# A relational graph layer: weights halved behind the sort, counting in smaller pieces, message pairs on ScalarE, whole products ahead of the edge stages

## The chip, the cores and the metric

The kernel runs on one core of a Trainium2 chip. The metric is the device time of one execution in microseconds (us); lower is better. TensorE is called PE, VectorE DVE, ScalarE ACT, GpSimd POOL, and SyncE, which issues most of the transfers, SP.

## The reference, cut to what matters

```python
h = jnp.maximum(_layernorm(x, axis=-1), 0.0)           # x: 50000 x 256
seg = dst * 8 + edge_type                              # 12500 edges, dst sorted, 8 types
sums = segment_sum(h[src], seg, 50000 * 8)
cnt = segment_sum(ones, seg, 50000 * 8)
mean = (sums / maximum(cnt, 1.0)).reshape(50000, 8, 256)
out = einsum('nri,rio->no', mean, W) + h @ W_root + bias
return x + relu(out)
```

Each node is normalised and multiplied by `W_root`; each edge adds its source's normalised row times the matrix of its type, divided by the number of edges with the same target and type. All of it is fp32.

## The kernel before

The 50000 rows are taken in 98 steps of 512 rows (four tiles of 128). Two tiles make a pair, and a pair is a job. A job on a pair goes through the engines like this: DVE takes the statistics (`bn`, L655) two steps ahead and makes the scale and the shift from them (`scales`, L663 and L665), with a square root by ACT between (`deviations`, L548). ACT normalises two jobs ahead (`norm`, L560). PE transposes (`turn`, L1041). ACT copies the transposed pair out of PSUM (`evacuate`, L568). PE multiplies (`product`, L1084, or L1067 for an edge job). DVE applies the relu and adds the input (`finish`, L897). SP stores the step and loads the step nine ahead.

A product is done in one of two ways. In a *split* job ACT's copy is the rounded half `hT_a`, DVE takes the remainder `hT_b` (`split`, L887), and PE runs twelve matmuls: `hT_a` with `wr_a`, `hT_a` with `wr_b`, `hT_b` with `wr_a`. In a *whole* job PE multiplies the unsplit fp32 pair by the unsplit weights, and DVE does nothing for it. `SPLIT` says which pairs of which stage are split. Edge jobs are always split. The bias enters PSUM in one of two ways as well: ACT copies it in ahead of the job (`seed`, L588, for the pairs that `SEEDED` names), or PE adds it with one bf16 matmul (L1073).

The steps run through seven stages, and node rows are worked on in all of them:

- PRE, 4 steps: DVE works out each edge's place in an order by type (`first_tasks`, two to a step, among them `places` with L714 and L715). The weights of the types arrive in `w_sb`, which lies in the same memory as `gs`. In step 1 ACT rounds them to `w_a` in `WPARTS` parts (`round_weights`, L597) and POOL subtracts, giving `w_b` (L462). In program order this is ahead of all of POOL's other work on the edges.
- SORT, 10 steps: POOL (L469) and at times DVE (L745) make one-hot rows, DVE makes one-hot tiles (`one_hot_tiles`, L746), PE multiplies them (`permute`, L1030); the sum is the sorted list of sources.
- LINK, 6 steps: DVE hands over the list (L754), and POOL begins to gather source rows with indirect transfers (L475), six tiles to a step of MSG, into a ring of five slots in `gs`.
- MSG, 18 steps with the jobs E D E D E: E is an edge pair, D a node pair. The products of E go back into `gs`; ACT copies the pairs that `COPIED` names (`take_message`, L593, one job later), DVE the others (L901). SP stores a step's messages once all three are there (`edges_done`), which also frees the slot for POOL. At the end of a step DVE does one of `msg_tasks`, which count the edges of equal target and type: scans over 100 x 1024 elements in both directions (L805, L808), joins between blocks, the reciprocal (L851 to L854). PE turns a few small tiles for them (`turn_ends`, `turn_carries`, `turn_weights`) behind its third job.
- BRIDGE, 4 steps: POOL waits for the last stored messages and gathers them by target (L489).
- AGG, 25 steps with the jobs E D E D: PE adds the weighted messages of a block to a target's product (`join`, L1097), with a row carried from block to block (L579, L926).
- ROOT, 31 steps of nodes only, while POOL scatters the targets' rows (L532).

Statistics for an edge step are large: in the last two steps of LINK DVE takes five pairs for a step of MSG, in the last two of BRIDGE four for one of AGG. Within a step of MSG they are spread over the first four jobs by this line, with `pieces` running over the pairs of two steps ahead:

```python
many = 2 if i == (0 if st.kind == AGG else 3) else 1
bn(far, [q for _, q in zip(range(many), pieces)])
```

All orders are fixed in the program; an engine takes its instructions in that order and waits where a semaphore says so.

Of the kernel before, what the change touches and what calls it, by code (L numbers as in the profile page):

```python
# [37 lines left out]
COPIED = (0, 1)  # L38

WPARTS = 4  # L40

SEEDED = {PRE: (), SORT: (0, 1), LINK: (0, 1), MSG: (1,), BRIDGE: (0, 1), AGG: (0, 1), ROOT: (1,)}
# [46 lines left out]
class Plan:  # L89

    def __init__(self, n, f, e, r):
# [15 lines left out]
        for st in self.steps:  # L107
            st.jobs, count = [], [0, 0]
            for c in ORDER.get(st.kind, "DD"):
# [3 lines left out]
                halves = not is_dense or pair in SPLIT[st.kind]  # L113
# [15 lines left out]
def build(nc, x, src, dst, etype, W, W_root, bias, out):  # L129
# [15 lines left out]
    with ctx:  # L145
# [206 lines left out]
        def edges_done(eng, st):  # L352

            if st.kind == MSG:
                eng.wait_ge(fin_c, max(j.c for j in st.jobs if j.copied) + 1)
            eng.wait_ge(fin_e, max(j.e for j in st.jobs if not j.dense and not j.copied) + 1)
# [12 lines left out]
        def _(sp):  # L369
# [66 lines left out]
        def _(pool):  # L436
# [34 lines left out]

# [66 lines left out]
        def _(act):  # L538
# [66 lines left out]
            for st in pl.steps:  # L605
# [4 lines left out]
                for i, j in enumerate(st.jobs):  # L610
# [9 lines left out]
                    if st.s == 1:  # L620
                        for c in (2 * i, 2 * i + 1):
                            round_weights(c)
                    if i == 0 and after_edges and st.kind in EDGES:
                        deviations(nxt)
                if far and st.kind not in EDGES:
                    deviations(far)

        @block.vector
        def _(dve):
# [174 lines left out]
            def forward_runs():  # L804
                link(V.tensor_tensor_scan(rank[:, 0:FLAT], notfirst[:, 0:FLAT], onehot[:, 0:FLAT], 0.0, ALU.mult, ALU.add))  # L805

            def backward_runs():
                link(V.tensor_tensor_scan(back[:, ::-1], notfirst[:, FLAT + 1:0:-1], onehot[:, ::-1], 0.0,  # L808
                                          ALU.mult, ALU.add))
# [8 lines left out]
            def join_blocks():  # L818
                from_pe()
                link(V.tensor_copy(link_row[:, :, :].rearrange("r c b -> r (c b)"), psP[0:R, 0:4 * BLOCKS]))  # L820
                link(V.memset(carry_row[:, :, :], 0.0))
                tl, hd, jn, wh = (link_row[:, c, :] for c in range(4))
                fa, fc, ga, gc, cf, cb = (carry_row[:, c, :] for c in range(6))
# [4 lines left out]
                link(V.tensor_tensor(gc[:, 0:B - 1], jn[:, 1:B], hd[:, 1:B], ALU.mult))  # L828
                link(V.tensor_tensor_scan(cf, fa, fc, 0.0, ALU.mult, ALU.add))
                to_pe(V.tensor_tensor_scan(cb[:, ::-1], ga[:, ::-1], gc[:, ::-1], 0.0, ALU.mult, ALU.add))  # L830

            def forward_joined():
# [3 lines left out]
                forward_runs()  # L836

            def backward_joined():
# [5 lines left out]
                backward_runs()  # L844

            def own_counts():
                link(V.tensor_tensor(rank[:, 0:FLAT], rank[:, 0:FLAT], back[:, 0:FLAT], ALU.add))
                link(V.tensor_tensor(rank[:, 0:FLAT], rank[:, 0:FLAT], onehot[:, 0:FLAT], ALU.mult))

            def weights():  # L850
                link(V.tensor_reduce(roww[:, :], by_type(rank).rearrange("b r j -> b j r"), AX_X, ALU.add))  # L851
# [10 lines left out]
            def steps_needed():  # L862
                link(V.tensor_copy(need_i[:, 0, :], need[:, 0, :]))
                link(V.tensor_scalar(need_i[:, 1, :], need_i[:, 0, :], 9, None, ALU.arith_shift_right))
                link(V.tensor_scalar(need[:, 0, :], need[:, 0, :], float(LASTROW), None, ALU.is_ge))
# [5 lines left out]
            msg_tasks = {0: take_destinations, 1: destination_rows, 2: destination_columns, 3: same_rows,  # L871
# [285 lines left out]
```

## Time and profile before

| what | value |
|---|---|
| median of 3 runs | 724.07 us (722.88 to 725.06) |
| profiled execution | 723.6 us, of which 721.8 us are the span of the trace |
| PE busy | 669.0 us (93%) |
| DVE busy | 654.3 us (91%) |
| ACT busy | 603.8 us (84%) |
| POOL busy | 463.6 us (64%) |
| mean granted clock of PE | 0.986 of full speed |

The span runs from the first to the last instruction. Busy time of one engine overlaps that of the others, so the shares don't add up; how they stand in each stage is in the rows below.

### The profile page before, as it was taken

To read this page: it belongs to the slowest core of one execution; us is meant where nothing else is said; L and a number is where in the kernel's file an instruction comes from. 1 tells how busy PE (TensorE), PEld (TensorE's weight loads), DVE (VectorE), ACT (ScalarE), POOL (GpSimd) and SP (SyncE) were. 2 spreads that over 40 slices of the span, in tenths; PEclk is the share of its full clock that TensorE was granted. 3 is DMA by queue.
4 is the path that set the end of the run, shared out by engine and by line. 5 is a ranking of instruction groups with operands and counts; after the bars stand their busy time and mean duration, and the time that the engine had idled before them with its cause. 6 is when DMAs were issued, how large, how long until landed. Compare 5 with 4: busy or idle time off the path is not lost.

```text
span 721.8 us, 16666 instructions
## 1 busy us (share of the span) xinstructions
PE 669.0 (93%) x5255; PEld 642.0 (89%) x5255; DVE 654.3 (91%) x1398; ACT 603.8 (84%) x1279; POOL 463.6 (64%) x523
## 2 busy tenths in 40 slices
PE   4689999799998989998999999999999999999990
PEld 3579999799998989997999999999999999999990
DVE  6999999899999999879999999999999889999980
ACT  4566689799998889998888889888888889999980
POOL 2669927746777777406777777777777777752221
PEclk9999999999999999999999999999999999999996
DMA  6644559878888788958877787778776679998741
GB/s 214 264 164 155 176 175 298 308 246 269 277 272 279 252 274 229 332 194 294 267 247 233 241 239 248 244 235 253 245 234 241 238 240 361 359 356 297 255 172 51
DMA packets 68617, 179.16 MB, mean 248 GB/s; under 512 B 10461, under 2 KB 27256, under 8 KB 68534
## 3 DMA queue, kind: packets, MB, share of 16 engines
q1 hardware_dynamic: 48582, 125.53, 50.3%
q0 software_dynamic: 19536, 51.79, 23.5%
q8 instruction: 46, 0.75, 0.4%
q10 hardware_dynamic: 416, 0.79, 0.3%
q14 instruction: 37, 0.30, 0.1%
HBM read 101.08 MB, written 78.56 MB: 249 GB/s over the span
## 4 chain that ended last, share of the span: by engine, by line
PE 70%; DVE 22%; issue 3%; ACT 2%; DMA 1%; POOL 0%; SPq 0%; POOLq 0%; DVEq 0%; ACTq 0%
PE psO L1084 39%; PE psT L1041 14%; PE psO L1067 7%; DVE raw L655 6%; PE psO L1097 6%; DVE xr L897 4%; DVE tiles L746 3%; DVE hT_b L887 3%; PE psO L1073 3%; DMA xr<-in_x_dram 1%; ACT h L560 1%; DVE back L808 1%; DVE rank L805 1%; PE psR L1030 1%; ACT hT_a L568 1%
## 5 line engine op out<-in xcount | busy, mean ns | idle before, releaser
L560 ACT ACTIVATE h<-xr,nmean,rstd 128x256 f32<-128x256 f32 x392 | 212.4, 591 | 33.1 <-DVE nmean L665 32.4
L887 DVE TENSOR_TENSOR hT_b<-psT,hT_a 128x512 fp32r<-128x512 f32 x282 | 192.1, 681 | 24.6 <-ACT hT_a L568 23.4
L1041 PE MATMUL psT<-ident,h 128*128 128x128 f32 x1200 | 182.1, 275 | 12.9 <-ACT h L560 12.8
L568 ACT ACTIVATE hT_a<-psT 128x512 fp32r<-128x512 f32 x282 | 165.8, 588 | 21.3 <-PE psT L1041 18.3
L1084 PE MATMUL psO<-wr_a,hT_a 128*128 128x256 f32 x912 | 174.2, 313 | 0.0
L1041 PEld LDWEIGHTS psT<-ident,h 128*128 128x128 f32 x1200 | 143.6, 142 | 25.1 <-issue 10.2
L1084 PE MATMUL psO<-wr_a,hT_b 128*128 128x256 f32 x912 | 148.5, 285 | 15.2 <-DVE hT_b L887 15.0
L475 POOL DMA_INDIRECT gs<-in_x_dram,gidx x108 | 108.7, 1006 | 57.5 <-issue 31.4
L1084 PE MATMUL psO<-wr_b,hT_a 128*128 128x256 f32 x912 | 145.6, 282 | 0.0
L532 POOL DMA_INDIRECT out_dram<-orow,oidx x99 | 97.6, 986 | 74.0 <-SPq L408 40.2
L1084 PEld LDWEIGHTS psO<-wr_a,hT_b 128*128 128x128 f32 x912 | 124.8, 191 | 18.7 <-DVE hT_b L887 18.4
L897 DVE SCALAR_TENSOR_TENSOR xr<-psO,xr 128x512 f32<-128x512 f32 x196 | 133.7, 682 | 4.0 <-PE psO L1084 2.7
L1084 PEld LDWEIGHTS psO<-wr_a,hT_a 128*128 128x128 f32 x912 | 130.5, 190 | 4.3 <-ACT hT_a L568 0.2
L655 DVE BATCH_NORM_STATS2 raw<-xr 128x6 f32<-128x512 f32 x196 | 130.2, 698 | 2.8 <-DMA xr<-in_x_dram 2.7
L489 POOL DMA_INDIRECT gs<-msgs,midx x100 | 94.8, 948 | 58.1 <-issue 29.6
L1084 PEld LDWEIGHTS psO<-wr_b,hT_a 128*128 128x128 f32 x912 | 124.2, 189 | 0.0
L481 POOL DMA_INDIRECT orow<-in_x_dram,gidx x100 | 94.7, 947 | 30.5 <-issue 29.9
L588 ACT ACTIVATE psO<-bias_two 128x512 f32<-128x512 f32 x139 | 82.9, 596 | 0.0
L560 ACT ACTIVATE h<-orow,nmean,rstd 128x256 f32<-128x256 f32 x100 | 54.4, 592 | 16.5 <-DVE nmean L671 16.5
L1097 PE MATMUL psO<-gs,smat 128*128 128x256 f32 x200 | 59.4, 378 | 0.9 <-DVE gs L926 0.9
L560 ACT ACTIVATE h<-gs,nmean,rstd 128x256 f32<-128x256 f32 x108 | 58.6, 593 | 0.2 <-DVE nmean L665 0.2
L469 POOL TENSOR_SCALAR lanes<-iota_f,coll 128x128 f32<-128x128 f32 x90 | 52.9, 608 | 7.0 <-DVE coll L735 7.0
(177 smaller groups left out, 784.6 us busy)
## 6 DMA issues: line engine op xcount, KB each, us to landing
out_dram<-xr SPq DMA_DIRECT2D x98, 512.0 KB, 3.5
xr<-in_x_dram SPq DMA_DIRECT2D x97, 512.0 KB, 5.9
msgs<-gs SPq DMA_DIRECT2D x18, 768.0 KB, 4.5
smat<-dsts SPq DMA_DIRECT2D x25, 256.0 KB, 5.8
gs<-in_L_gnn_W_dram SPq DMA_DIRECT2D x2, 1024.0 KB, 11.3
gs<-in_x_dram,gidx POOLq DMA_INDIRECT x108
orow<-in_x_dram,gidx POOLq DMA_INDIRECT x100, 4.1
gs<-msgs,midx POOLq DMA_INDIRECT x100, 5.0
```

The lines of the kernel that those rows point to most:

```text
L475: G.indirect_dma_start(out=gs[:, st.gx + k, :], out_offset=None, in_=x[:, :], in_offset=bass.IndirectOffsetOnAxis(ap=gidx[:, c:c + 1], axi ...
L481: G.indirect_dma_start(out=orow[:, place(b), :], out_offset=None, in_=x[:, :], in_offset=bass.IndirectOffsetOnAxis(ap=gidx[:, TILES + b:TI ...
L489: G.indirect_dma_start(out=gs[:, st.gm + k, :], out_offset=None, in_=msgs[:, :], in_offset=bass.IndirectOffsetOnAxis(ap=midx[:, c:c + 1], ...
L532: G.indirect_dma_start(out=out[:, :], out_offset=bass.IndirectOffsetOnAxis(ap=oidx[:, b:b + 1], axis=0), in_=orow[:, place(b), :], in_offs ...
L560: ins = A.activation(h[j.n % 2][:, c, :], rows1, ACT.Relu, scale=rstd[u][:, t:t + 1], bias=nmean[u][:, t:t + 1])
L568: A.activation(into[j.n % 2][:, :, :], psT[j.n % 2][:, :, :], ACT.Copy).then_inc(hT_ready, 1)
L655: ins = V.bn_stats(raw[st.s % 2][:, 2 * q:2 * q + 2, :].rearrange("p t c -> p (t c)"), rows2.rearrange("p t f -> p f t"))
L887: V.tensor_tensor(hT_b[j.n % 2][:, :, :], psT[j.n % 2][:, :, :], hT_a[j.n % 2][:, :, :].bitcast(F32), ALU.subtract).then_inc(hb_ready, 1)
L897: V.scalar_tensor_tensor(out=rows2, in0=psO[v][:, :, :], scalar=0.0, in1=rows2, op0=ALU.max, op1=ALU.add).then_inc(fin_d, 1)
L1041: ins = nc.tensor.transpose(psT[j.n % 2][:, t * KC + k, :], h[j.n % 2][:, t, k * P:(k + 1) * P], ident[:, :])
L1084: ins = MM(psO[v][:, t, :], left[u][:, t * KC + k, :], right[:, k, :], start=False, stop=(not j.agg and i == len(terms) - 1 and t == 1 and ...
L1097: MM(psO[j.n % PSLOTS][:, c, :], smat[st.nth % 2][:, b % ATILES, :], gs[:, st.gm + b % ATILES, :], start=False, stop=True, skip_group_chec ...
```

## The change

The weights are rounded by ACT in eight parts, one at the end of each of the first eight steps of SORT, and POOL subtracts them behind its last one-hot row. The loads of x for steps 4 and 5 go ahead of the weights'. All three message pairs of a step are copied by ACT, and no node job of MSG is seeded: PE adds the bias there. In steps 18 and 19 (the last two of LINK) and 40 and 41 (the last two of BRIDGE) no job is split; all eight are whole. In MSG the statistics are taken as 2, 1, 2 pairs behind the first three jobs instead of 1, 1, 1, 2. The counting tasks are cut: each scan and the reduction in halves, and each piece is bound to a step and to a job of it.

```diff
-COPIED = (0, 1)
-WPARTS = 4
-SEEDED = {PRE: (), SORT: (0, 1), LINK: (0, 1), MSG: (1,), BRIDGE: (0, 1), AGG: (0, 1), ROOT: (1,)}
+COPIED = (0, 1, 2)
+WPARTS = 8
+SEEDED = {PRE: (), SORT: (0, 1), LINK: (0, 1), MSG: (), BRIDGE: (0, 1), AGG: (0, 1), ROOT: (1,)}
...
+            whole = st.kind in (LINK, BRIDGE) and st.s + 2 >= self.first[st.kind + 1]
...
-                halves = not is_dense or pair in SPLIT[st.kind]
+                halves = not is_dense or pair in SPLIT[st.kind] and not whole
...
-            for s in range(2, 4):
+            for s in range(2, 5):
                 load_x(s)
             for t in range(2):
                 sp.dma_start(bias_two[:, t, :], b1.broadcast_to([P, F])).then_inc(s_btwo, 16)
+            load_x(5)
             for k in range(KC):
                 sp.dma_start(w_sb[:, k * R * F:(k + 1) * R * F].rearrange("p (r o) -> p r o", r=R),
                              W[:, k * P:(k + 1) * P, :].rearrange("r p o -> p r o")).then_inc(s_w, 16)
-            for s in range(4, XRING):
+            for s in range(6, XRING):
                 load_x(s)
...
-            for c in range(WPARTS):
-                pool.wait_ge(s_rounded, c + 1)
-                G.tensor_tensor(w_b[:, part(c)], w_sb[:, part(c)], w_a[:, part(c)].bitcast(F32),
-                                ALU.subtract).then_inc(s_halved, 1)
-
             pool.wait_ge(s_cols, 1)
             for b in range(BLOCKS):
                 if not lanes_on_dve(b // BATCH):
                     wait(pool, s_perm, b + 1 - RING)
                     G.tensor_scalar(lanes[:, b % RING, :], iota_f[:, :], coll[:, b:b + 1], None,
                                     ALU.is_equal).then_inc(s_lane, 1)
+
+            for c in range(WPARTS):
+                pool.wait_ge(s_rounded, c + 1)
+                G.tensor_tensor(w_b[:, part(c)], w_sb[:, part(c)], w_a[:, part(c)].bitcast(F32),
+                                ALU.subtract).then_inc(s_halved, 1)
...
-                    if st.s == 1:
-                        for c in (2 * i, 2 * i + 1):
-                            round_weights(c)
...
+                if st.kind == SORT and st.nth < WPARTS:
+                    round_weights(st.nth)
...
-                            many = 2 if i == (0 if st.kind == AGG else 3) else 1
+                            many = 2 if i == 0 or i == 2 else 1
...
-                        if last and st.kind == MSG and st.nth in msg_tasks:
-                            msg_tasks[st.nth]()
+                        if st.kind == MSG and (st.nth, i) in msg_tasks:
+                            msg_tasks[st.nth, i]()
...
-            msg_tasks = {0: take_destinations, 1: destination_rows, 2: destination_columns, 3: same_rows,
-                         4: forward_runs, 5: backward_runs, 6: run_ends, 7: join_blocks, 8: forward_joined,
-                         9: backward_joined, 10: own_counts, 11: weights, 12: take_weights, 13: steps_needed}
+            msg_tasks = {(0, 4): take_destinations, (1, 4): destination_rows, (2, 4): destination_columns,
+                         (3, 4): same_rows, (4, 3): forward_low, (4, 4): forward_high,
+                         (5, 3): backward_high, (5, 4): backward_low, (6, 3): clear_carries, (6, 4): run_ends,
+                         (7, 3): take_ends, (7, 4): join_blocks, (8, 1): carry_counts,
+                         (8, 4): forward_joined, (9, 3): forward_high, (9, 4): take_carried,
+                         (10, 3): backward_high, (10, 4): backward_low, (11, 3): both_ways, (11, 4): own_counts,
+                         (12, 3): first_counts, (12, 4): last_counts, (13, 1): weights, (13, 4): take_weights,
+                         (14, 3): steps_needed, (14, 4): steps_stored}
...
-                        if st.nth == 12:
+                        if st.nth == 13:
                             turn_weights()
```

## Rows read from the trace of the kernel before

**Rows 1.** Stages: window, length, then busy us of PE, PEld, DVE, ACT, POOL.

```profile
44.00:106.20 62.20, 62.09 (x473) 59.63 (x474) 60.93 (x177) 43.36 (x89) 50.96 (x87) 1.00 0.49 166
106.20:136.40 30.20, 25.77 (x205) 24.35 (x204) 29.42 (x65) 26.11 (x56) 20.92 (x22) 0.98 0.88 302
136.40:321.00 184.60, 176.35 (x1472) 173.65 (x1471) 169.76 (x312) 169.18 (x342) 116.13 (x117) 0.99 0.80 262
321.00:340.50 19.50, 16.45 (x129) 15.16 (x128) 18.28 (x39) 16.54 (x37) 10.58 (x12) 1.00 0.85 290
340.50:580.00 239.50, 238.62 (x1840) 226.62 (x1839) 219.71 (x494) 210.91 (x474) 181.60 (x191) 1.00 0.77 243
```

**Rows 2.** Timeline of PRE: start us, duration us, engine, line.

```profile
23.77 11.26 POOL L462 TENSOR_TENSOR w_b<-gs,w_a 128x1024 fp32r<-128x1024 f32 x4 [19.42 <-ACT w_a L597]
23.96 3.23 DVE L714 TENSOR_TENSOR rank<-rank,total 100x1024 f32<-100x1024 f32 x1
...
30.75 1.97 DVE L665 SCALAR_TENSOR_TENSOR nmean<-raw,rstd 128x4 f32<-128x4 f32 x1
...
43.94 1.55 PE L1030 MATMUL psR<-tiles,lanes 128*128 128x108 f32 x10 [1.00 <-DVE tiles L746]
```

**Rows 3.** Groups by line over the span: busy us, mean ns, idle before.

```profile
L593 ACT ACTIVATE gs<-psO 128x512 f32<-128x512 f32 x36 | 21.0, 584 | 0.6 <-PE psO L1067 0.6
...
L901 DVE COPY gs<-psO 128x512 f32<-128x512 f32 x18 | 12.3, 681 | 0.1
...
L848 DVE TENSOR_TENSOR rank<-rank,onehot 100x1024 f32<-100x1024 f32 x1 | 1.2, 1224 | 0.0
```

**Rows 4.** Timeline at the end of SORT, DVE and POOL.

```profile
83.67 1.52 DVE L746 TENSOR_SCALAR tiles<-iota_f,colq,cols_ 128x108 f32<-128x108 f32 x5
...
95.92 0.16 DVE L665 SCALAR_TENSOR_TENSOR nmean<-raw,rstd 128x4 f32<-128x4 f32 x1
...
96.60 1.31 DVE L746 TENSOR_SCALAR tiles<-iota_f,colq,cols_ 128x108 f32<-128x108 f32 x5
...
83.60 11.35 POOL L469 TENSOR_SCALAR lanes<-iota_f,coll 128x128 f32<-128x128 f32 x19
109.08 1.18 POOL L475 DMA_INDIRECT gs<-in_x_dram,gidx  x1 [14.12 <-DVE gidx L754]
```

**Rows 5.** The chain that ended last: a whole product, a split one.

```profile
102.53 1.73 PE psO L1084 x8
...
149.32 1.43 PE psO L1084 x12
```

**Rows 6.** Timeline of PE at the end of LINK.

```profile
124.22 0.72 PE L1084 MATMUL psO<-wr_a,hT_a 128*128 128x256 f32 x4
...
129.02 0.75 PE L1084 MATMUL psO<-wr_a,hT_b 128*128 128x256 f32 x4 [1.74 <-DVE hT_b L887]
...
136.61 1.20 PE L1067 MATMUL psO<-w_a,hT_a 128*128 x4
```

**Rows 7.** Timeline of PE in PRE: a bias matmul and its product.

```profile
20.07 0.38 PE L1073 MATMUL psO<-bias_rows,ones_all 128*128 128x512 bf16 x1
20.29 1.89 PE L1084 MATMUL psO<-wr_sb,hT 128*128 128x256 f32 x8
```

**Rows 8.** Two steps of MSG, columns as in rows 1; PEclk follows POOL.

```profile
147.00:156.50 9.50, 9.50 (x84) 9.46 (x82) 8.94 (x19) 9.30 (x21) 3.38 (x4) 1.00 0.71 240
...
261.30:273.00 11.70, 9.97 (x87) 9.73 (x84) 11.42 (x20) 9.49 (x20) 8.88 (x10) 1.00 0.79 267
```

**Rows 9.** Timeline of PE in BRIDGE and at the start of AGG.

```profile
323.33 0.66 PE L1041 MATMUL psT<-ident,h 128*128 128x128 f32 x4 [0.54 <-ACT h L560]
...
334.50 0.74 PE L1084 MATMUL psO<-wr_a,hT_b 128*128 128x256 f32 x4 [1.15 <-DVE hT_b L887]
...
339.85 0.74 PE L1084 MATMUL psO<-wr_a,hT_b 128*128 128x256 f32 x4 [1.35 <-DVE hT_b L887]
...
343.54 0.67 PE L1097 MATMUL psO<-gs,smat 128*128 128x256 f32 x2 [0.88 <-DVE gs L926]
```

More of the change, by code:

```diff
@@ L352, in edges_done @@
         def edges_done(eng, st):
-            if st.kind == MSG:
-                eng.wait_ge(fin_c, max(j.c for j in st.jobs if j.copied) + 1)
-            eng.wait_ge(fin_e, max(j.e for j in st.jobs if not j.dense and not j.copied) + 1)
+            wait(eng, fin_c, max([j.c + 1 for j in st.jobs if j.copied], default=0))
+            wait(eng, fin_e, max([j.e + 1 for j in st.jobs if not j.dense and not j.copied], default=0))
         def part(c):
@@ L802, in same_rows, with forward_runs, forward_low, forward_high @@
                 link(V.memset(by_type(notfirst)[:, :, 1:2], 1.0))
[L804 to L809, printed above, removed]
+            def forward_runs(half):
+                c = slice(half * FLAT // 2, (half + 1) * FLAT // 2)
+                link(V.tensor_tensor_scan(rank[:, c], notfirst[:, c], onehot[:, c], 0.0, ALU.mult, ALU.add))
+            def forward_low():
+                forward_runs(0)
+            def forward_high():
+                forward_runs(1)
+            def backward_high():
+                link(V.tensor_tensor_scan(back[:, FLAT:FLAT // 2:-1], notfirst[:, FLAT + 1:FLAT // 2 + 1:-1],
+                                          onehot[:, FLAT:FLAT // 2:-1], 0.0, ALU.mult, ALU.add))
+            def backward_low():
+                link(V.tensor_tensor_scan(back[:, FLAT // 2::-1], notfirst[:, FLAT // 2 + 1:0:-1],
+                                          onehot[:, FLAT // 2::-1], 0.0, ALU.mult, ALU.add))
             def run_ends():
@@ L816, in run_ends, with clear_carries, take_ends, join_blocks @@
                                       rowd[:, P - 1:P].broadcast_to([BLOCKS, R]), ALU.is_equal))
-            def join_blocks():
+            def clear_carries():
+                link(V.memset(carry_row[:, :, :], 0.0))
+            def take_ends():
                 from_pe()
                 link(V.tensor_copy(link_row[:, :, :].rearrange("r c b -> r (c b)"), psP[0:R, 0:4 * BLOCKS]))
-                link(V.memset(carry_row[:, :, :], 0.0))
+            def join_blocks():
                 tl, hd, jn, wh = (link_row[:, c, :] for c in range(4))
-                fa, fc, ga, gc, cf, cb = (carry_row[:, c, :] for c in range(6))
+                fa, fc, ga, gc = (carry_row[:, c, :] for c in range(4))
                 B = BLOCKS
@@ L828, in join_blocks, with carry_counts @@
                 link(V.tensor_tensor(gc[:, 0:B - 1], jn[:, 1:B], hd[:, 1:B], ALU.mult))
+            def carry_counts():
+                fa, fc, ga, gc, cf, cb = (carry_row[:, c, :] for c in range(6))
                 link(V.tensor_tensor_scan(cf, fa, fc, 0.0, ALU.mult, ALU.add))
@@ L835, in forward_joined, with take_carried @@
                 link(V.tensor_copy(by_type(onehot)[:, :, 0], psR[0:BLOCKS, 0:R]))
-                forward_runs()
-            def backward_joined():
+                forward_low()
+            def take_carried():
                 link(V.memset(by_type(notfirst)[:, :, 0:2], 0.0))
@@ L864, in steps_needed, with steps_stored @@
                 link(V.tensor_scalar(need_i[:, 1, :], need_i[:, 0, :], 9, None, ALU.arith_shift_right))
+            def steps_stored():
                 link(V.tensor_scalar(need[:, 0, :], need[:, 0, :], float(LASTROW), None, ALU.is_ge))
```

12 lines of the change are left out of this document (9 added, 3 removed).

## The prediction

> **What bounds the kernel now.** I read the busy times by stage first. In SORT, AGG and ROOT there is little left: PE is busy 62.09 of 62.20 us and 238.62 of 239.50 us in the first two [rows 1], and whatever arrives earlier there leaves earlier by the same amount. In LINK, MSG and BRIDGE PE stands still for 30.20 - 25.77 = 4.4, 184.60 - 176.35 = 8.3 and 19.50 - 16.45 = 3.1 us, while DVE is busy for 29.42, 169.76 and 18.28 us of them [rows 1]. So PE sets the pace, and it pauses where DVE is late.
>
> Next I read the timeline of PRE and the waits of PE. SORT begins with PE waiting for DVE's first tiles [rows 2], so PRE is as long as DVE's work. In PRE three of DVE's instructions are far too long. L714 takes 3.23 us and its neighbour L715 about as much, though L848 does the same on the same shape in 1.22 us [rows 2, 3]; L665, on four columns, takes 1.97 us, and 0.16 us at the end of SORT [rows 2, 4]. All three read two tensors in SBUF, and all three run while POOL halves the weights, from 23.77 to 35.03 us [rows 2]. The page of the profile shows no wait for them, since they wait inside the instruction.
>
> In LINK and BRIDGE the pauses lie at the third term of a product: PE waits for `hT_b`, which is queued on DVE behind the statistics of an edge step, five or four pairs at once [rows 6, 9]. In MSG a step without much counting lasts 9.50 us and PE fills all of it; the step with L851 to L854 lasts 11.70 us, in which DVE is busy 11.42 us and PE 9.97 us [rows 8].
>
> **Part 1, the weights leave PRE.** L714 and L715 fall to L848's duration: 2 x (3.23 - 1.22) = 4.0 us. L665 falls by 1.97 - 0.16 = 1.8 us [rows 2 to 4]. DVE works through PRE almost without a pause, so SORT starts 5.8 us earlier. The rounding that leaves ACT's step 1 helps PE there, which was not the bound. Loads of x for steps 4 and 5 come earlier, so the shorter PRE doesn't run into them. I count 5.8 us; the bounds are 0 (something else binds PRE) and 5.8.
>
> What this costs in SORT: eight roundings by ACT, each half of a 1024-column one. ACT is busy 43.36 of 62.20 us there [rows 1], so they are hidden; without that cover it would be about 0.6 us, the time of a copy of that size [rows 3], in each of eight steps. POOL's halvings now begin after the last one-hot row, at 83.60 + 11.35 = 94.95 us on the clock of before, and take 11.26 us at most if all four parts cost what they cost in PRE. POOL stood idle for 14.12 us there, waiting for the list [rows 4], so the gathers queued behind the halvings on POOL start no later; if they did, the statistics of the first edge step would follow.
>
> But DVE is again beside the halvings, now in the last two steps of SORT. L665 runs there twice and can be held once per piece, 11.26 / 8 = 1.4 us. The tiles of L746 are the open price. They run five at a time in 1.52 us while POOL makes one-hot rows, and in 1.31 us when POOL is idle [rows 4]: a POOL instruction over SBUF costs them 0.04 us each, not a stop. If they were stopped like L714, DVE could lose up to 9 us, of which I estimate 3 to be covered, since tiles are made one half step ahead of their use. The bounds are 0 and 6 us lost on PE; I take 0.5, near the row of the tiles.
>
> This is the place where a rule stands against the change. The Trainium skill, "SBUF — State Buffer", section "Who interferes with whom", says that DVE and GpSimd share a pair of ports under an exclusive lock, that an instruction of DVE with two SBUF inputs contends with a GpSimd instruction that reads SBUF, and that `tensor_scalar` can take both ports in a fast mode and then contends as well. The first half agrees with L714, L715 and L665 above; the second, if L746 and the one-hot rows met its conditions, should show in the tiles beside L469, and they show 0.21 us in five. By the rule the loss in SORT would be the upper bound, 6 us.
>
> **Part 2, whole products ahead of the edge stages.** A whole product takes 1.73 us on PE and a split one 1.43 [rows 5]: 0.3 us more for each of eight jobs, 2.4 us, half in LINK and half in BRIDGE. DVE drops eight splits of about 0.6 us from start to start, 2.4 us in either stage, and PE no longer waits for `hT_b` in those jobs. In LINK PE starts the first such product at 124.22 us and the first edge product at 136.61 [rows 6], 12.4 us for four jobs, in which two waits like the 1.74 us one lie and a stretch where PE is slow after them. Four jobs at 1.73 us, with about 0.44 us of transposes each, take 8.7 us. The gain is 3.7 us. DVE, by its own queue, is 2.4 us earlier, which is the lower bound if PE then waits for the first edge job's `hT_b`; it was ahead of PE by over a microsecond at that point, so I take 3.7.
>
> In BRIDGE the waits are 1.15, 1.35 and 0.88 us [rows 9]; less 1.2 us for four whole products, 2.2 us. The third wait is behind the memset of the carried row on DVE, which comes 2.4 us earlier. The 0.54 us at the beginning of the stage [rows 9] go because DVE's last copy (0.68 us, [rows 3]) no longer stands ahead of `scales`. Together 2.7 us; bounds 1.2 and 2.9. The last messages are now copied by ACT in BRIDGE's first job, 1 to 2 us later, and their store and POOL's gathers with them; the carried row needs the first four tiles only, and it was DVE that PE waited for last.
>
> **Part 3, MSG.** PE gets 18 bias matmuls that ACT's seeds spared it. The matmul's product starts 0.22 us behind it [rows 7], so 18 x 0.22 = 4.0 us. A step that only PE bounds goes from 9.50 to 9.72 us: 18 of them are 175.0 us. Before, the stage was 184.60 - 18 x 9.50 = 13.6 us above that floor [rows 1, 8]. DVE loses 18 copies of 0.68 us, 12.3 us [rows 3], and does the counting in pieces half as long, at most about 2.4 us to a step. In the heaviest step this takes off the copy and the reciprocal's part of L851 to L854, about 2 of DVE's 11.42 us: 9.4 to 9.7 us, on a level with PE. DVE also no longer waits for the last edge product of a step before it goes on. What is left: `weights` stands in the second job of step 13 and PE turns its result behind the third, which I expect to cost nearly 1 us once; and four or five steps with two halves of a scan. Bounds: nothing of the 13.6 us is left (175.0) or all of it (188.6). I take 4 left, since DVE's relief is nearly the whole excess: 179.0 us, a gain of 5.6.
>
> ACT gets one copy more and one seed less per step, instructions of one shape (0.58 us, [rows 3]), and stays at 9.3 us of work [rows 8]. The third copy stands one job later in ACT's queue; behind it wait the next evacuations. ACT waited for a product ahead of its 36 copies only once, 0.6 us [rows 3].
>
> **The sum.** 5.8 - 0.5 + 3.7 + 2.7 + 5.6 = 17.3 us. The profiled execution took 723.6 us, half a microsecond under the median of the runs, so I forecast 706.3 us. The tail behind the last product stays.
>
> **The rivals.**
>
> *The halvings stop DVE in SORT as they did in PRE.* It is the case of the Trainium skill's rule on the shared ports ("SBUF — State Buffer", "Who interferes with whom"). For it: L714, L715 and L665. Against it: the tiles beside the one-hot rows [rows 4]. It costs up to 6 us instead of 0.5: 712 us. Chance 0.15.
>
> *MSG keeps its pauses.* The pieces of counting now also stand in the fourth job, ahead of splits that PE needs, and edge statistics are asked for one job earlier, so a late gather would stop DVE. For it: DVE has 9 us of work in the lightest steps [rows 8]. Against it: the copies that go are worth 12.3 of 13.6 us. If 9 us remain instead of 4, 711 us; if all, 716. Chance 0.18.
>
> *The change doesn't do what it says in PRE*: loads or ACT bind as soon as DVE is quicker, and LINK gains no more than DVE's 2.4 us. Then 5.8 goes to about 3 and the whole is 710 us. Chance 0.05.
>
> *Slower: ACT becomes the bound of MSG.* It has 9.3 us of work in a 9.50 us step [rows 8], and a third copy in its queue that waits for a product. If each step loses d to this, the stage loses 18 d; the 17.3 us are gone at d = 0.96, that is, at steps of about 10.9 us, and beyond that the kernel is slower, 727 us at 11.1. The single wait of 0.6 us ahead of 36 copies [rows 3] speaks against it. Chance 0.03.
>
> **How the numbers follow.** My own case has 0.59, and alone reaches from 702.5 (nothing left in MSG) to 709. The range runs from 702 to 712.5: it takes in the first rival, most of the second and the third, and leaves out the last microseconds of the second and the slower case. A change of 0.3%, about 2 us, is what a measurement of this kernel can tell from none. Every case but the last ends well under 722, so faster has 0.95, the same 0.02, slower 0.03.
>
> **What would show it.** In the profile after: L714 and L715 near 1.2 us, and PE's first L1030 near 38 us; POOL's L462 in eight pieces behind L469, with L746 beside them at 0.25 to 0.3 us each (step 1 right) or above 0.5 (the first rival); first edge product 9 to 10 us earlier than before; MSG in 177 to 181 us with waits for `hT_b` of well under 4 us in all; BRIDGE without the 1.15 and 1.35 us waits. I am wrong if ACT's copies show long waits for PE, if DVE waits for `gs` ahead of L655, or if the early gain is not seen at the start of AGG.

## The result: 3 us faster where 17 were forecast

The changed kernel takes 721.01 us (median of 6 runs, 719.86 to 721.90), the kernel before 724.24 us beside it (6 runs, 722.88 to 725.06). The ratio is 0.9958, with an interval of 0.9945 to 0.997: faster by 3.0 us, where 17.3 were forecast; 706.3 us and the range of 702 to 712.5 were missed.

The first view of the profile after that answers to [rows 1] is the table by stages. The columns are window, length, busy time of PE, PEld, DVE, ACT and POOL with the number of instructions, granted clock, DMA share and GB/s.

```profile
38.00:109.00 71.00, 64.92 (x464) 61.26 (x465) 68.11 (x177) 46.72 (x96) 60.93 (x95) 0.95 0.46 160
109.00:137.10 28.10, 27.29 (x200) 25.26 (x198) 26.38 (x60) 25.45 (x55) 18.35 (x20) 1.00 0.83 283
137.10:321.60 184.50, 180.07 (x1488) 177.67 (x1488) 161.62 (x303) 166.79 (x343) 119.59 (x119) 0.98 0.81 267
321.60:338.40 16.80, 16.57 (x111) 14.83 (x110) 15.03 (x34) 16.19 (x35) 7.81 (x9) 1.00 0.87 283
```

In LINK and BRIDGE the pauses are gone: PE stands still for 28.10 - 27.29 = 0.8 and 16.80 - 16.57 = 0.2 us, where it stood for 4.4 and 3.1 [rows 1]. But SORT, where PE never paused before, now has 6.1 us of pauses, at a granted clock of 0.95. And MSG is as long as it was, though DVE has 8 us less to do in it.

Five marks on PE's timeline show where the time was won and lost: the first and the last permute of SORT, MSG's first and last edge products, and the first join of AGG.

| mark | before | after | gained in this stretch | forecast |
|---|---|---|---|---|
| first permute | 43.94 | 37.91 | 6.0 | 5.8 |
| last permute | 104.09 | 107.97 | -9.9 | -0.5 |
| MSG's first edge product | 136.61 | 137.31 | 3.2 | 3.7 |
| MSG's last edge product | 319.27 | 319.85 | 0.1 | 5.6 |
| first join | 343.54 | 341.44 | 2.7 | 2.7 |

Three of five terms came out as forecast. SORT missed by 9.4 us and MSG by 5.5.

**SORT.** The end of SORT on DVE, then on POOL and PE, from the timeline after (start, duration, engine, line; in brackets the idle time before it and what ended it). Its tiles are L747, its `nmean` L666; they answer to [rows 4].

```profile
88.61 4.25 DVE L747 TENSOR_SCALAR tiles<-iota_f,colq,cols_ 128x108 f32<-128x108 f32 x5
92.98 1.05 DVE L666 SCALAR_TENSOR_TENSOR nmean<-raw,rstd 128x4 f32<-128x4 f32 x1
94.55 4.69 DVE L747 TENSOR_SCALAR tiles<-iota_f,colq,cols_ 128x108 f32<-128x108 f32 x5
101.57 1.30 DVE L747 TENSOR_SCALAR tiles<-iota_f,colq,cols_ 128x108 f32<-128x108 f32 x5
...
89.06 9.87 POOL L471 TENSOR_TENSOR w_b<-gs,w_a 128x512 fp32r<-128x512 f32 x8
112.95 1.18 POOL L477 DMA_INDIRECT gs<-in_x_dram,gidx  x1 [14.02 <-DVE gidx L755]
...
101.10 1.22 PE L1122 MATMUL psO<-wr_a,hT_b 128*128 128x256 f32 x4 [4.20 <-DVE hT_b L925]
105.06 3.07 PE L1122 MATMUL psO<-wr_sb,hT 128*128 128x256 f32 x8
```

Five tiles beside the halvings take 4.25 and 4.69 us, and 1.30 when POOL is idle. The view of these lines by their durations (least, median, most, in ns) says how:

```profile
L471 POOL TENSOR_TENSOR w_b<-gs,w_a x8: 1258/1266/1289, 89.1 to 97.7; 128x512 fp32r<-128x512 f32 x8
...
L747 DVE TENSOR_SCALAR tiles<-iota_f,colq,cols_ x100: 319/331/1328, 36.4 to 102.5; 128x108 f32<-128x108 f32 x100
```

The longest tile is about as long as one piece of the halving, so I read it as held until that piece is done. DVE loses 2.9 + 3.4 us on ten tiles and 0.9 on L666. PE waits behind it three times, 0.76, 0.93 and 4.20 us, 5.9 in all. After the longest wait PE runs at about half the clock:

```profile
95.00:101.00 6.00, 1.69 (x12) 1.42 (x12) 6.00 (x9) 2.65 (x7) 3.93 (x4) 0.97 0.51 175
101.00:108.00 7.00, 6.90 (x27) 6.38 (x28) 4.62 (x13) 4.14 (x9) 0.00 (x0) 0.54 0.39 132
270.00:275.50 5.50, 1.75 (x16) 1.55 (x13) 3.32 (x9) 2.17 (x5) 4.09 (x5) 0.93 0.85 301
275.50:282.00 6.50, 6.46 (x32) 6.28 (x33) 3.62 (x6) 2.71 (x6) 4.87 (x6) 0.54 0.43 120
```

PE was busy for 1.69 of 6 us. In the next 7 us it is busy throughout with a granted clock of 0.54, the lower of its two levels; a whole product takes 3.07 us in place of 1.89 [rows 7]. The 7 us are worth 7 x (1 - 0.54) = 3.2 us. With the waits that is 9.1 of the 9.4 us.

**MSG.** From one step's first edge product to the next one's, twelve of seventeen steps take 9.71 to 9.80 us, as the sum had it (9.72). One takes 16.87 us: step 13, in which DVE computes `weights` (L882 to L884) and PE turns the result. DVE and PE in it, then POOL's transfers in the step before:

```profile
273.54 0.70 DVE L656 BATCH_NORM_STATS2 raw<-gs 128x6 f32<-128x512 f32 x1 [2.04 <-DMA gs<-in_x_dram,gidx]
274.53 0.95 DVE L884 RECIPROCAL roww<-roww 100x128 f32<-100x128 f32 x1
...
275.54 0.43 PE L1059 MATMUL psP<-ident,roww 100*128 100x100 f32 x1 [3.78 <-DVE roww L884]
276.85 1.42 PE L1122 MATMUL psO<-wr_a,hT_a 128*128 128x256 f32 x4
...
265.59 0.94 POOL L477 DMA_INDIRECT gs<-in_x_dram,gidx  x1 [0.30 <-issue]
266.84 0.94 POOL L477 DMA_INDIRECT gs<-in_x_dram,gidx  x1 [0.30 <-issue]
268.09 0.95 POOL L483 DMA_INDIRECT orow<-in_x_dram,gidx  x1 [0.30 <-issue]
```

DVE waits 2.04 us for a gather before the statistics L656; `weights` is queued behind these, and PE waits 3.78 us for it. The half clock is there again, in the last of the windows above, for 6.5 us, 3.0 us' worth. Wait and clock are 6.8 of the 7.1 us that this step is over the others. The gather is late since POOL has used up its lead: from the gathers for step 7 on it issues six edge gathers and two `orow` gathers to a step, one every 1.25 us, 10.0 us to a step, and up to 11.9 where some take 1.5 us or longer. Before that it is ahead and waits for a buffer to come free (the store `msgs` out of `gs`). The first line here is the last such wait that is longer than the 0.30 us between any two issues, the second the last that names a store at all; none follows in the stage:

```profile
183.56 0.94 POOL L477 DMA_INDIRECT gs<-in_x_dram,gidx  x1 [1.13 <-DMA msgs<-gs]
...
194.28 0.95 POOL L477 DMA_INDIRECT gs<-in_x_dram,gidx  x1 [0.30 <-DMA msgs<-gs]
```

Before the change POOL had the same transfers to issue, but the steps 7 to 12 took 11.0 us in the mean. Now they take 10.0, from step 9 on 9.75, less than POOL's transfers.

### The profile page after: what moved, and what is told of

Read it like the earlier page. It is cut to its first block, busy times and chain, and to the rows that moved or that the text cites. A ratio compares the mean times of both kernels' runs of the same rounds, so it can differ in the third digit from the quotient of the medians.

```text
span 720.1 us, 16599 instructions
## 1 busy us (share of the span) xinstructions
PE 675.9 (94%) x5241; PEld 647.6 (90%) x5241; DVE 641.9 (89%) x1377; ACT 600.2 (83%) x1283; POOL 463.9 (64%) x527
## 4 chain that ended last, share of the span: by engine, by line
PE 65%; DVE 15%; POOL 9%; issue 4%; DMA 3%; ACT 2%; SPq 0%; POOLq 0%; ACTq 0%; DVEq 0%
PE psO L1122 38%; PE psT L1079 13%; POOL gs L477 7%; PE psO L1135 6%; PE psO L1105 5%; DVE tiles L747 5%; DVE raw L656 3%; DVE xr L935 3%; PE psO L1111 3%; POOL orow L483 2%; DVE hT_b L925 1%; DMA gs<-in_x_dram,gidx 1%; DMA xr<-in_x_dram 1%; DMA msgs<-gs 1%; ACT h L562 1%
## 5 line engine op out<-in xcount | busy, mean ns | idle before, releaser
L925 DVE TENSOR_TENSOR hT_b<-psT,hT_a 128x512 fp32r<-128x512 f32 x274 | 187.3, 684 | 29.5 <-ACT hT_a L570 26.8
L570 ACT ACTIVATE hT_a<-psT 128x512 fp32r<-128x512 f32 x274 | 161.3, 589 | 27.2 <-PE psT L1079 23.6
L1122 PE MATMUL psO<-wr_a,hT_a 128*128 128x256 f32 x880 | 171.0, 316 | 0.2 <-ACT hT_a L570 0.2
L1122 PE MATMUL psO<-wr_a,hT_b 128*128 128x256 f32 x880 | 142.8, 285 | 5.2 <-DVE hT_b L925 5.2
L1122 PE MATMUL psO<-wr_b,hT_a 128*128 128x256 f32 x880 | 141.1, 283 | 0.0
L1122 PEld LDWEIGHTS psO<-wr_a,hT_a 128*128 128x128 f32 x880 | 128.2, 190 | 5.4 <-ACT hT_a L570 0.7
L656 DVE BATCH_NORM_STATS2 raw<-xr 128x6 f32<-128x512 f32 x196 | 128.7, 699 | 3.0 <-DMA xr<-in_x_dram 2.9
L1122 PEld LDWEIGHTS psO<-wr_a,hT_b 128*128 128x128 f32 x880 | 121.5, 192 | 6.6 <-DVE hT_b L925 6.4
L1122 PEld LDWEIGHTS psO<-wr_b,hT_a 128*128 128x128 f32 x880 | 120.1, 190 | 0.0
L483 POOL DMA_INDIRECT orow<-in_x_dram,gidx x100 | 98.2, 982 | 30.5 <-issue 29.9
L590 ACT ACTIVATE psO<-bias_two 128x512 f32<-128x512 f32 x121 | 71.8, 593 | 0.0
```

The lines of the kernel that those rows point to most:

```text
L483: G.indirect_dma_start(out=orow[:, place(b), :], out_offset=None, in_=x[:, :], in_offset=bass.IndirectOffsetOnAxis(ap=gidx[:, TILES + b:TI ...
L570: A.activation(into[j.n % 2][:, :, :], psT[j.n % 2][:, :, :], ACT.Copy).then_inc(hT_ready, 1)
L656: ins = V.bn_stats(raw[st.s % 2][:, 2 * q:2 * q + 2, :].rearrange("p t c -> p (t c)"), rows2.rearrange("p t f -> p f t"))
L925: V.tensor_tensor(hT_b[j.n % 2][:, :, :], psT[j.n % 2][:, :, :], hT_a[j.n % 2][:, :, :].bitcast(F32), ALU.subtract).then_inc(hb_ready, 1)
L1122: ins = MM(psO[v][:, t, :], left[u][:, t * KC + k, :], right[:, k, :], start=False, stop=(not j.agg and i == len(terms) - 1 and t == 1 and ...
```

## The experiments

The medians are over four runs, beside the kernel before in the same set; where a kernel is compared with another experiment, it is by their ratios to before. Line numbers differ from kernel to kernel: L746, L747 and L748 are all the tiles.

**The weights' move alone.** Part 1 put into the kernel before.

```diff
-WPARTS = 4
+WPARTS = 8
...
-            for c in range(WPARTS):
-                pool.wait_ge(s_rounded, c + 1)
-                G.tensor_tensor(w_b[:, part(c)], w_sb[:, part(c)], w_a[:, part(c)].bitcast(F32),
-                                ALU.subtract).then_inc(s_halved, 1)
...
                     G.tensor_scalar(lanes[:, b % RING, :], iota_f[:, :], coll[:, b:b + 1], None,
                                     ALU.is_equal).then_inc(s_lane, 1)
+            for c in range(WPARTS):
+                pool.wait_ge(s_rounded, c + 1)
+                G.tensor_tensor(w_b[:, part(c)], w_sb[:, part(c)], w_a[:, part(c)].bitcast(F32),
+                                ALU.subtract).then_inc(s_halved, 1)
...
+                if st.kind == SORT and st.nth < WPARTS:
+                    round_weights(st.nth)
```

> Only the first part of the change on the kernel before: rounding by ACT in eight steps of SORT, halving by POOL behind its one-hot rows, the loads of x for steps 4 and 5 ahead. My theory after the two traces: the halvings hold DVE's tiles in SORT. PRE 6.0 us shorter, then about 9.9 us lost at the end of SORT (tiles near 1.3 us each beside POOL, a wait of about 4 us of PE for the split, some 7 us of PE at half clock behind it): about 4 us slower than before, 727 to 729. Rival: the loss in SORT comes from the other parts (longer PE work ahead, other orders on DVE) and the first part alone keeps its 6 us: 718.

Measured: 726.42 us against 722.66, ratio 1.0049 [1.0033, 1.0066]. In its timeline the ten tiles beside the halvings are held as in the full change:

```profile
88.86 4.23 DVE L746 TENSOR_SCALAR tiles<-iota_f,colq,cols_ 128x108 f32<-128x108 f32 x5
...
94.78 4.69 DVE L746 TENSOR_SCALAR tiles<-iota_f,colq,cols_ 128x108 f32<-128x108 f32 x5
```

That is 3.5 us slower by the ratio, a little under the 4 expected: the part that was to win most made the kernel slower by itself. The rest of the change won what this one lost.

**The halvings behind the last tile.** One wait ahead of them on POOL.

```diff
+            pool.wait_ge(s_tile, BLOCKS // BATCH)
             for c in range(WPARTS):
                 pool.wait_ge(s_rounded, c + 1)
```

> The changed kernel, but POOL waits for DVE's last batch of tiles before its first halving. If the tiles are what the halvings hold, SORT loses nothing: 9 to 10 us faster than the changed kernel, 711 to 712, with every L747 near 0.33 us, one or two L666 of up to 1.4 us, and the first gather no later than in the changed kernel. Rival (ACT's roundings in SORT, or PE waiting for the normalised rows, are what costs): 719 to 721, SORT as long as in the changed kernel.

Measured: 713.41 us against 722.66, ratio 0.9871 [0.9855, 0.9888]. The end of SORT on DVE and POOL:

```profile
90.68 1.31 DVE L748 TENSOR_SCALAR tiles<-iota_f,colq,cols_ 128x108 f32<-128x108 f32 x5
95.75 1.25 DVE L667 SCALAR_TENSOR_TENSOR nmean<-raw,rstd 128x4 f32<-128x4 f32 x1
...
95.72 9.99 POOL L472 TENSOR_TENSOR w_b<-gs,w_a 128x512 fp32r<-128x512 f32 x8 [6.67 <-DVE tiles L748]
106.00 1.18 POOL L478 DMA_INDIRECT gs<-in_x_dram,gidx  x1 [0.29 <-POOL w_b L472]
```

The tiles are back at 1.31 us, the last permute is at 98.18 in place of 107.97, and 8.0 of these 9.8 us are still there at MSG's first edge product (129.29 against 137.31). Between the medians the gain is 7.6 us, by the ratios 6.3, less than the 9 to 10 expected. Two `nmean` are still held (1.25 us here and 0.91 us at 104.82), which costs PE nothing. The first gather now waits for the halvings, and LINK pays for it: 2 us of the 10 are lost again there.

**The same with the halvings behind the tiles, in the kernel before.** Part 1 alone, mended.

```diff
-WPARTS = 4
+WPARTS = 8
...
+            pool.wait_ge(s_tile, BLOCKS // BATCH)
+            for c in range(WPARTS):
+                pool.wait_ge(s_rounded, c + 1)
...
+                if st.kind == SORT and st.nth < WPARTS:
+                    round_weights(st.nth)
```

> The first part alone on the kernel before, with the halvings behind DVE's last tiles. If the port is all that was wrong with it, the 6 us of PRE stay: 717 to 718, 8 to 10 us faster than the first part as it was made. Rival: LINK of the kernel before, which is bound by DVE, pays for the halvings that now lie beside it: 720 to 722.

Measured: 718.83 us against 723.08, ratio 0.9933 [0.9908, 0.9958]. By this one wait the part goes from 0.5% slower to 0.7% faster, 4.8 us. That lies between the two cases expected: the tiles were most of what was wrong with it, and not all 6.0 us of PRE stay.

**Does any work of POOL hold the tiles?** In the changed kernel POOL's eight pieces get one input in place of two. This leaves out the second halves of the weights; its time is that of a single run.

```diff
-                G.tensor_tensor(w_b[:, part(c)], w_sb[:, part(c)], w_a[:, part(c)].bitcast(F32),
-                                ALU.subtract).then_inc(s_halved, 1)
+                G.tensor_scalar(w_b[:, part(c)], w_sb[:, part(c)], 0.0, None, ALU.mult).then_inc(s_halved, 1)
```

> The changed kernel with POOL's subtraction replaced by an instruction on the same 128x512 pieces that reads one tensor (it leaves the weights' second half at zero). If any POOL instruction that reads SBUF holds the tiles for as long as it runs, L747 beside it takes as long as a piece, about 1 us, and SORT stays long. Rival: only an instruction with two inputs in SBUF does: L747 stays near 0.33 us, and the run is 6 to 10 us faster than the changed kernel.

Measured: 710.43 us (before: 723.33). Its timeline at the same place, with the durations of the tiles in it (least, median, most, in ns), and POOL's first gather:

```profile
88.64 11.71 POOL L471 TENSOR_SCALAR w_b<-gs 128x512 fp32r<-128x512 f32 x8
...
88.20 2.01 DVE L746 TENSOR_SCALAR tiles<-iota_f,colq,cols_ 128x108 f32<-128x108 f32 x5
...
L746 DVE TENSOR_SCALAR tiles<-iota_f,colq,cols_ x15: 319/518/743, 88.2 to 96.8; 128x108 f32<-128x108 f32 x15
...
104.25 1.18 POOL L476 DMA_INDIRECT gs<-in_x_dram,gidx  x1 [3.91 <-DVE gidx L754]
```

The pieces are longer, 1.48 us, and yet five tiles take only 1.9 to 2.0 us, in the mean (1.97 - 1.31) / 5 = 0.13 us more each. The delay is uneven: the longest of the fifteen tiles takes 743 ns, half a piece, where in the changed kernel it took 1328, a whole one. So the tiles came out between the two cases expected, the time by the ratio about where the second had it. Of PE's pauses in SORT one, of 0.85 us, is left. POOL's form with two inputs holds a tile for about a whole piece; this form, with one, does not. The edit changes both the number of inputs and the instruction (`tensor_scalar` for `tensor_tensor`), so which of the two decides is not shown. Either way the tiles beside the one-hot rows [rows 4] told little of the halvings: L469 is a `tensor_scalar` too, with one input from SBUF besides its scalar.

**The turn of the weights one step later.** The place of `weights` was the explanation that lay nearest for step 13.

```diff
-                         (12, 3): first_counts, (12, 4): last_counts, (13, 1): weights, (13, 4): take_weights,
-                         (14, 3): steps_needed, (14, 4): steps_stored}
+                         (12, 3): first_counts, (12, 4): last_counts, (13, 1): weights, (14, 4): take_weights,
+                         (15, 3): steps_needed, (15, 4): steps_stored}
...
-                        if st.nth == 13:
+                        if st.nth == 14:
                             turn_weights()
```

> The changed kernel, but PE turns the weights one step of MSG later, and the tasks behind it move one step on. If the wait of 3.8 us behind the turn and the half clock behind it are what step 13 loses, that step falls from 16.9 to under 10 us and the whole is 6 to 7 us faster than the changed kernel: 714 to 715. Rival: the late gather (2.0 us on DVE) stops PE in any order, in the next product for want of its split: 718 to 719, with a wait of PE for hT_b of about 1 to 2 us in that step.

Measured: 719.08 us against 722.66, ratio 0.995 [0.9934, 0.9967], hardly apart from the changed kernel's 0.9958. Steps 13 to 16 take 13.04, 10.10, 10.52 and 9.93 us. In the waits of this kernel (total us, times, longest) the gathers appear in the turn's place, and on PE's timeline a wait for `hT_b` in step 13:

```profile
DVE raw L656 <- DMA gs<-in_x_dram,gidx: 3.4, 2, 2.0
...
275.74 0.75 PE L1122 MATMUL psO<-wr_a,hT_b 128*128 128x256 f32 x4 [2.66 <-DVE hT_b L925]
```

The rival held: the turn's place decides where the pause is, not whether there is one.

**Both of these.** The one wait and the later turn together.

```diff
+            pool.wait_ge(s_tile, BLOCKS // BATCH)
...
-                        if st.nth == 13:
+                        if st.nth == 14:
```

> Both edits together. If the two losses are separate and are all that the forecast missed: 704 to 706 (the forecast was 706.3). Rival: MSG comes earlier against POOL's gathers, which begin no earlier, and DVE waits for them in more steps: 709 to 712, with waits of L656 for gs.

Measured: 713.55 us against 722.66, ratio 0.9873 [0.985, 0.9896], the same as without the later turn (0.9871) and above both cases expected. As its rival had it, DVE waits longer for gathers than with the later turn alone:

```profile
DVE raw L657 <- DMA gs<-in_x_dram,gidx: 6.2, 2, 3.5
```

**One `orow` gather fewer in each step.** POOL then issues seven transfers to a step, 8.75 us' worth; AGG's rows come later.

```diff
-AHEAD0, AHEAD = 7, 2
+AHEAD0, AHEAD = 7, 1
```

> The changed kernel with one row block gathered per step of MSG instead of two, so seven transfers of 1.25 us per step instead of eight; the blocks left over are gathered behind the last edge rows, where POOL waits anyway. If POOL's gathers are what MSG runs into (8 x 1.25 = 10.0 us against steps of 9.73 us), DVE's wait for gs goes, PE's wait for the weights falls from 3.8 to about 1.7 us, and the whole is 4 to 6 us faster than the changed kernel: 715 to 717. Rival: the wait is that of one late transfer, or of the weights' place alone: no change within 1 us.

Measured: 715.71 us against 723.33, ratio 0.9902 [0.9881, 0.9924]. POOL keeps its lead: it still waits for a free buffer at the end of the stage. DVE no longer waits for a gather in MSG, step 13 falls from 16.87 to 11.99 us, and less is left of PE's wait for the turn. The last of POOL's waits, from the timeline, and the wait of PE:

```profile
271.11 0.94 POOL L477 DMA_INDIRECT gs<-in_x_dram,gidx  x1 [0.59 <-DMA msgs<-gs]
...
PE psP L1059 <- DVE roww L884: 1.6, 1, 1.6
```

So POOL's transfers made the difference between a wait of 1.6 us, where the prediction had nearly 1, and one of 3.78 with a half clock behind it.

**This and the halvings behind the tiles.**

```diff
-AHEAD0, AHEAD = 7, 2
+AHEAD0, AHEAD = 7, 1
...
+            pool.wait_ge(s_tile, BLOCKS // BATCH)
```

> Halvings behind DVE's last tiles, and one row block per step instead of two. If the gathers are the second loss: no wait of DVE for gs in MSG, step 13 near 11.5 us, 707 to 709. Rival: with the halvings late the gathers begin no earlier than in the changed kernel, and waits for gs stay at the first steps: 711 to 713.

Measured: 709.44 us against 723.33, ratio 0.9817 [0.9791, 0.9843], just above the first case. The two repairs add up: the one is worth 0.87%, the other 0.56%, both together 1.41%.

**All three.** The later turn too.

```diff
-AHEAD0, AHEAD = 7, 2
+AHEAD0, AHEAD = 7, 1
...
+            pool.wait_ge(s_tile, BLOCKS // BATCH)
...
-                        if st.nth == 13:
+                        if st.nth == 14:
```

> Halvings late, one row block per step, and the turn of the weights one step later. If the three are all that the forecast missed: 705 to 707, all steps of MSG below 10.7 us. Rival: turning later brings nothing once the gathers are on time: the same as the kernel without it, within 1 us.

Measured: 708.39 us against 723.33, ratio 0.98 [0.9781, 0.9819]. It is the fastest of the kernels with the whole computation, ahead of both the kernel before and the changed one. It missed the 705 to 707 expected, and step 13 still takes 10.95 us. What the later turn adds, 0.17%, is within the intervals, so it is not shown to be worth anything. Its windows of SORT and of MSG:

```profile
38.00:98.20 60.20, 60.07 (x455) 57.62 (x456) 59.86 (x173) 44.58 (x92) 53.52 (x90) 1.00 0.48 168
129.50:307.00 177.50, 176.43 (x1476) 174.00 (x1477) 160.57 (x300) 165.24 (x341) 118.51 (x120) 1.00 0.83 275
```

PE pauses for 0.1 us in SORT and 1.1 in MSG, at full clock. From the first edge product of MSG to the last there are 177.06 us, against 182.66 before: 5.6 us less, the term of the sum. The stretch to the first join is 2.7 us shorter, and the first permute 5.9 us earlier. What this kernel lacks of the forecast is in LINK, and it is a price of the repair: the first gather starts at 106.00 us, behind the halvings that now wait for the tiles, DVE waits for one of the gathers, and behind DVE and ACT so does PE ahead of the first edge product. It starts 7.1 us earlier than before, where the sum had 9.0:

```profile
126.50 1.90 DVE L657 BATCH_NORM_STATS2 raw<-gs 128x6 f32<-128x512 f32 x3 [1.08 <-DMA gs<-in_x_dram,gidx]
...
129.47 1.00 PE L1106 MATMUL psO<-w_a,hT_a 128*128 x4 [1.31 <-ACT hT_a L571]
```


The three kernels that follow each take one part of the change out of this one, so that its worth is measured without the two stalls.

**The third copy and the seeds undone.**

```diff
-COPIED = (0, 1, 2)
+COPIED = (0, 1)
...
-SEEDED = {PRE: (), SORT: (0, 1), LINK: (0, 1), MSG: (), BRIDGE: (0, 1), AGG: (0, 1), ROOT: (1,)}
+SEEDED = {PRE: (), SORT: (0, 1), LINK: (0, 1), MSG: (1,), BRIDGE: (0, 1), AGG: (0, 1), ROOT: (1,)}
```

> The fastest version so far (halvings late, one row block per step, weights turned a step later) with the third message pair copied by DVE again and one node pair of MSG seeded by ACT again. PE saves 18 x 0.22 = 4 us, DVE gets 18 x 0.6 us back. If the cut tasks alone keep DVE from stopping PE: steps of 9.5 us without tasks and 1 to 4 us faster, 705 to 708. Rival (the copies are what relieves DVE): steps with tasks 10.2 to 10.6 us, 709 to 712.

Measured: 710.90 us against 723.08, ratio 0.9831 [0.981, 0.9853]. MSG's stretch is 179.71 us in place of 177.06: most steps with counting take 10.0 to 10.9 us (step 13 11.5), the light ones 9.5 to 9.9. The rival held: beside the cut tasks the copies are worth 2.7 us of MSG.

**The statistics of an edge step asked for as before.**

```diff
-                            many = 2 if i == 0 or i == 2 else 1
+                            many = 2 if i == (0 if st.kind == AGG else 3) else 1
```

> The fastest version so far with the statistics spread as before (1, 1, 1, 2 pairs). The first edge pair of a step is then asked for one job later. If what is left of step 13 (10.95 us, DVE waiting 1.1 us for gs) is the gather's lateness: 0.5 to 1 us faster. Rival: two pairs in the fourth job, beside a piece of counting, stop PE's last job in five to eight steps: 2 to 5 us slower.

Measured: 713.71 us against 723.08, ratio 0.9865 [0.9844, 0.9886]. MSG's stretch is 183.32 us, as long as before the change, with most of the steps that count at 10.5 to 10.9 us, and as the rival had it, PE waits for the third term of edge products again:

```profile
PE psO L1106 <- DVE hT_b L926: 3.7, 6, 0.7
```

Of the 6.3 us over the kernel with all three repairs 1.6 lie in step 0, which runs at a granted clock of 0.74 and 0.77 behind a single wait of 1.75 us ahead of the first edge product, and say nothing of the statistics. So a line that the prediction named only in a rival is worth 4.7 us of MSG: without it, the rest of part 3 gains under 1 us there.

**All products split.**

```diff
-            whole = st.kind in (LINK, BRIDGE) and st.s + 2 >= self.first[st.kind + 1]
+            whole = False
```

> The fastest version so far without whole products: the forecast's second part undone. LINK's and BRIDGE's waits for hT_b come back. By the forecast's terms (3.7 and 2.7 us) 6 us slower than that version, 714 to 715. Rival: with the stages shifted the waits lie elsewhere and PE gains 2.4 us of work: 707 to 710.

Measured: 712.35 us against 723.08, ratio 0.9856 [0.9833, 0.9878]. The waits of this kernel and those of the kernel with all three repairs, in this order:

```profile
PE psO L1123 <- DVE hT_b L926: 6.1, 9, 1.7
```

```profile
PE psO L1123 <- DVE hT_b L926: 1.5, 5, 0.6
```

The time lies between the two cases expected. MSG's first edge product comes 1.6 us later and the first join another 2.4 us. Part 2 is worth 4.0 us, on its own ground, where the sum gave it 6.4 together with what DVE's lighter queue does for the same waits.

## Why the prediction was wrong, step by step

**PRE was right.** L715 and L716 take 1.21 and 1.23 us, L666 0.16, and the first permute is at 37.91 us, 6.0 us earlier (forecast: 5.8).

**The failed step: the price of the halvings in SORT.** The prediction took 0.5 us with an upper bound of 6, "near the row of the tiles". That row showed tiles beside POOL's one-hot rows, instructions with one input, while L714, L715 and L665, which it had read rightly as held by the halvings, were the nearer rows: same instruction of POOL, same engine. The stage lost 9.9 us. The bound failed as well: it counted DVE's stops and took 3 us of them as covered, but gave no price to what PE does after a long wait, 3.2 us at half the clock. The 5.9 us of waits alone would have stayed within the bound.

The Trainium skill, "SBUF — State Buffer", section "Who interferes with whom", to which the prediction gave 0.15 as its first rival, says that `tensor_scalar` on DVE can take both port pairs and that then DVE and GpSimd exclude each other for a whole instruction. For the halvings the trace agrees: the longest tile takes 1328 ns, a piece 1266. Beside the one-input form the longest tile took 743 ns where a piece took 1484, so here an exclusion for a whole instruction is seen only against GpSimd's form with two inputs. The rival had the right mechanism, and 712 us for its time lacked the clock and the second stall. Two of the signs that the prediction gave of being wrong came up: tiles above 0.5 us, and a wait of DVE for `gs` ahead of the statistics.

**LINK and BRIDGE were right.** 3.2 us (3.7 forecast) and 2.7 us (2.7). That the gathers behind the halvings start no later held as well, in the order that was forecast: POOL waited 14.02 us for the list in the changed kernel, and 3.91 us in the kernel with one input, whose pieces are even longer and whose SORT is 8 us shorter. Only where the halvings wait for the last tile does the first gather wait for them (106.00 us, [0.29 <-POOL w_b L472]), and about 2 us are lost.

**The second failed step: "nearly 1 us once" for the weights in MSG.** Light steps take 9.71 to 9.74 us as worked out. The turn cost 7.1 us. The sum counted the work ahead of the turn on DVE; it did not ask whether POOL, whose eight transfers take 10.0 us to a step, could feed steps of 9.73 us. The second rival named the late gather, priced it as pauses spread over the stage (711 us), and gave no price to a long wait with half a clock behind it.

With the stalls out of the way the stage gains 5.6 us, the very number of the sum, but that is partly luck. The sum drew it from the copies and the cut counting and gave the order of the statistics nothing. With the copies and the cuts but the old order the stage gains under 1 us, with the new order and the cuts but without the third copy and the lost seeds 3.0 us.

**The rivals were taken one at a time.** Either alone gave 711 or 712 us, inside the range. Both came, each with a stretch at half clock: 706.3 + 9.4 + 6.1 = 721.8, with 6.1 for the 7.1 us over a step less the 1 us allowed; the profiled execution took 721.9, as the smaller misses of the other terms nearly cancel. The case of ACT as a bound did not show: among the waits of PE in MSG none is for ACT.

## What to carry to other kernels

When work of one engine moves beside another's, compare with a row of the same instruction on the moving side, not with any row of the same engine: a `tensor_scalar` and a two-input `tensor_tensor` of POOL did quite different things to DVE here. When a bound is made shorter, add up each other engine's work per step against the new length, the issuing of transfers too, since an engine that just kept up will now be late once its lead is used up. And price a long pause of PE with what follows it: here pauses of about 4 us cost 1.7 to 3.2 us more in clock, and pauses of about 1.7 us either nothing or as much again.

## What the runs showed of the hardware

Beside POOL's two-input pieces (128x512 fp32, 1.27 us) a `tensor_scalar` of DVE took up to 1328 ns in place of 331; beside its one-input pieces of 1.48 us up to 743 ns, 0.13 us more in the mean; beside its one-hot rows (128x128) 0.04 us more. A short instruction of DVE was held for up to a piece as well: `nmean` took 1.05 us in the changed kernel and 1.25 with the halvings behind the last tile, in place of 0.16, and 1.97 beside the pieces of twice the length in the kernel before [rows 2].

The granted clock fell to 0.54 after the waits of 4.20 and 3.78 us, and the lower level, 1.2 GHz, held for nearly all of the next 7 us of work. It is not the same every time. In the kernel with the weights' move alone PE waits 4.19 us at the same place, after the same 1.69 us of work in 6.0, and the windows behind it give 0.66 and then 0.85:

```profile
101.00:104.50 3.50, 3.17 (x18) 3.17 (x19) 3.47 (x11) 2.07 (x5) 0.00 (x0) 0.66 0.02 5
104.50:108.00 3.50, 3.50 (x21) 3.17 (x20) 2.33 (x6) 2.30 (x6) 0.00 (x0) 0.85 0.80 269
```

So the same pause cost 1.7 us there in place of 3.2. In the kernel with the halvings behind the last tile the 3.79 us wait at the turn was followed by 0.60 for 3.5 us and 0.92 for 4 us, 1.7 us again.

Shorter pauses differ as much. After the 1.70 us wait at the turn in the kernel with the two repairs the clock stayed at 1.00:

```profile
264.00:267.00 3.00, 1.56 (x13) 1.52 (x14) 2.90 (x7) 1.18 (x4) 2.37 (x3) 1.00 0.75 268
267.00:270.00 3.00, 3.00 (x29) 3.00 (x27) 2.30 (x5) 2.49 (x6) 2.37 (x3) 1.00 0.75 89
```

In LINK of the kernel before it stayed at 1.00 behind the 1.74 us wait [rows 6], and fell behind a second one, of 1.76 us, that ended at 134.79 us; the kernel with the statistics as before shows the like behind its single wait of 1.75 us:

```profile
134.70:138.70 4.00, 3.78 (x18) 3.52 (x19) 3.20 (x8) 2.82 (x6) 3.09 (x4) 0.57 0.86 315
```

```profile
132.00:136.00 4.00, 4.00 (x28) 3.85 (x28) 1.91 (x3) 2.55 (x6) 3.09 (x4) 0.77 0.88 300
```

What decides between these cases wasn't tried.
